# Dynamic convolution spread through the attention loop, image by image, in an eight-core megakernel

**Profile.** One profiled execution on the slowest core, in us unless ns is written; L12 is line 12 of the kernel. 1 busy time (PEld: TensorE's weight loads), 2 busy tenths in 40 slices (PEclk: granted clock), 3 DMA queues, 4 the chain that ended last, 5 costly groups with the idle time before them and its releaser, 6 DMA issues.

```text
span 576.1 us, 7267 instructions; the slowest of 8 cores (567.3 to 576.1 us)
## 1 busy us (share of the span) xinstructions
PE 424.0 (74%) x2449; PEld 303.9 (53%) x2449; DVE 389.0 (68%) x866; ACT 215.1 (37%) x445; POOL 148.3 (26%) x190
## 2 busy tenths in 40 slices
PE   2264968999788889899987689954527552865997
PEld 1221333739766656577765567754413142443797
DVE  3699574665286667867676877878886898764342
ACT  1242331111226456778755101000417760553332
POOL 4220020303002200543354744464400063100000
PEclk9755879797859889999997679987655767667699
DMA  5300002569777636650044408592000017500000
GB/s 124 99 1 0 2 0 65 183 215 267 239 187 206 153 93 135 138 141 2 3 152 142 133 14 252 146 248 101 1 1 1 0 38 182 165 0 1 1 1 15
DMA packets 38791, 55.39 MB, mean 96 GB/s; under 512 B 6572, under 2 KB 34706, under 8 KB 37730
## 3 DMA queue, kind: packets, MB, share of 16 engines
q1 hardware_dynamic: 36320, 52.93, 33.1%
q10 hardware_dynamic: 2434, 1.99, 1.3%
HBM read 37.42 MB, written 12.44 MB: 87 GB/s over the span
## 4 chain that ended last, share of the span: by engine, by line
PE 42%; DVE 26%; DMA 11%; SPq 9%; issue 5%; ACT 5%; POOL 1%; ACTq 0%; DVEq 0%; POOLq 0%
DMA q_slot<-nmx_rows 6%; PE ps L1188 4%; SPq L575 3%; PE ps L1428 3%; PE ps L931 3%; PE ps L1080 3%; PE ps L1418 3%; PE ps L1172 3%; DMA arena<-in_L_ffn_b_dram 3%; SPq L563 2%; PE ps L949 2%; DVE arena L2236 2%; PE ps L1119 2%; PE ps L962 2%; DVE arena L2095 2%
## 5 line engine op out<-in xcount | busy, mean ns | idle before, releaser
L1792 DVE TENSOR_REDUCE nmx<-ps 128x2 f32<-128x512 f32 x96 | 63.6, 679 | 35.8 <-PE ps L931 35.5
L1452 ACT ACTIVATE arena<-ps 128x512 f32<-128x512 f32 x96 | 55.9, 589 | 49.1 <-PE ps L949 48.6
L949 PE MATMUL ps<-q_slot,k_slot 114*128 114x256 f32 x192 | 44.9, 319 | 9.1 <-DMA q_slot<-nmx_rows 8.1
L931 PE MATMUL ps<-k_slot,q_slot 112*128 112x256 f32 x192 | 46.4, 337 | 3.3 <-DMA q_slot<-arena 3.3
L931 PEld LDWEIGHTS ps<-k_slot,q_slot 112*128 112x128 f32 x192 | 33.7, 216 | 11.6 <-issue 8.0
L949 PEld LDWEIGHTS ps<-q_slot,k_slot 114*128 114x128 f32 x192 | 31.1, 201 | 15.8 <-DMA q_slot<-nmx_rows 9.8
L840 POOL TENSOR_TENSOR arena<-arena 96x256 f32<-96x256 f32 x30 | 20.7, 727 | 53.4 <-ACT arena L1595 53.4
L2095 DVE TENSOR_TENSOR arena<-arena 128x1728 f32<-128x1728 f32 x16 | 31.7, 1990 | 3.1 <-DMA arena<-v_rows 3.0
L1119 PE MATMUL ps<-arena,wqkv 96*96 96x512 f32 x64 | 32.5, 672 | 1.6 <-issue 1.6
L962 PE MATMUL ps<-arena 128*17 128x256 f32 x384 | 27.3, 405 | 0.0
L1134 PE MATMUL ps<-arena,rel_bd 96*96 96x128 f32 x128 | 24.7, 371 | 3.2 <-DVE arena L1977 3.2
(11 more groups left out here) (335 smaller groups left out, 1003.4 us busy)
## 6 DMA issues: line engine op xcount, KB each, us to landing
arena<-v_rows SPq DMA_DIRECT2D x16, 864.0 KB, 7.8
k_slot<-scr_k_top SPq DMA_DIRECT2D x12, 192.0 KB, 3.8
q_slot<-scr_q_top SPq DMA_DIRECT2D x12, 192.0 KB, 4.6
arena<-in_L_ffn_w_dram SPq DMA_DIRECT2D x1, 2304.0 KB, 13.1
q_slot<-arena SPq DMA_DIRECT2D x18, 96.0 KB, 2.5
res<-in_x_dram SPq DMA_DIRECT2D x4, 384.0 KB, 6.5
k_slot<-arena SPq DMA_DIRECT2D x8, 192.0 KB
v_rows<-arena SPq DMA_DIRECT2D x8, 192.0 KB, 2.4
```

The lines of the kernel that those rows point to most:

```text
L931: last = nc.tensor.matmul(ps[:, SCORE_BANKS[j % 3], st * S:(st + 1) * S], q[0:-2, st * P:(st + 1) * P], k[0:-2, :], start=True, stop=True)
L949: last = nc.tensor.matmul(ps[:, 2 + i % 2, tt * S:(tt + 1) * S], k[:, tt * P:(tt + 1) * P], q[:, :], start=True, stop=True)
L1452: nc.scalar.activation(probs[:, i % 8, :], ps[:, 2 + i % 2, :], ACT.Exp).then_inc(a.p_ready, 1)
L1792: vec.tensor_reduce(mine, ps[:, SCORE_BANKS[j % 3], :].rearrange("p (t s) -> p t s", s=S), AX, ALU.max, negate=True).then_inc(a.mx_ready, 1)
```

**Old kernel.**

| what | value |
|---|---|
| median of three runs | 578.14 us |
| the profiled execution | 578.2 us, span 576.1 us of core 1 |
| spans of the cores | 567.3 to 576.1 us, mean granted clock 0.804 to 0.827 |
| TensorE, VectorE, ScalarE, GpSimd busy over the span | 74%, 68%, 37%, 26% |
| L1452 exponentials | 96 at 589 ns |
| L1595 taps on ScalarE | 60 at 497 ns |
| L2095 weighing a window | 16 at 1990 ns |
| L2103 window sum on VectorE, in 180 to 345 us | 6 at 1635 ns |
| L1215 value product, in 180 to 345 us | 40 records, 358 to 379 ns |
| load of the feed-forward's weights on the chain, 377.02 us on | 14.58 us |

**Task.**

```python
x = x + _L1_conv_ref(_gn(x), ...)                      # attention, 12 heads of 16, 256 tokens
t = _to_tokens(x)
t = t + _L2_attn_ref(_ln_t(t), ...)                    # dynamic convolution
t = t + _L2_ffn_ref(_ln_t(t), ...)                     # quantised feed-forward, ranges over all images

def _sdconv(query, dw_w, pw_w, pw_b, ak_w, ak_b, pt_w, pt_b):     # H = 12, K = 9
    dw = depthwise_conv(x, dw_w)                       # nine taps over the tokens
    pw = jnp.einsum('bhil,hoi->bhol', dwg, pw_w).reshape(b, d, l) + pw_b[None, :, None]
    conv_attn = key_conv_attn * query
    kern = jnp.einsum('blhi,hki->blhk', ca, ak_w) + ak_b.reshape(H, K)
    w = jax.nn.softmax(kern, axis=-1)
    v = query @ pt_w.T + pt_b
    out = jnp.einsum('blkhd,blhk->blhd', winh, w).reshape(b, l, d)   # nine shifted copies of v
```

**Patch.** All of an image's convolution now has fixed steps in the loop, twelve steps after the image before: norm at 31 + 12b (it was 42), taps at 34 and 35, products from 37 to 41, gate at 42, kernels at 44, softmax up to 47, weighing in six thirds at 48 to 54 and the sums on GpSimd at 51 and 55. The loop is run 56 steps past the last head instead of 15, and the list behind it is gone. ScalarE multiplies four taps instead of six and TensorE five instead of three, for images 0 to 6; image 7 has all nine on TensorE, uses bank 0, and its steps follow each other more closely. The row sums of images 0 to 6 are left to GpSimd alone, those of image 7 to TensorE. The score banks are two instead of three, since bank 7 is given to the convolution. Windows, padded queries and kernels live in rings of two images. The last image's statistics are taken behind the first seven images' norm of the feed-forward.

```diff
-        SCORE_BANKS = (0, 1, 7)
-        TAIL = 15
-
-        NORM_AT, TAPS_AT, POINT_AT = 42, 45, 64
-        TAP_ADDS = KC * SPREAD // 2 + 2 * KC
+        SCORE_BANKS, SUM_BANKS = (0, 1), (2, 3)
+        TAIL = 56
 
         LAST_STEP = NB * NH + TAIL
-        KERN_AT = (85, 103)
-        VALUES_AT = (84, 87, 92, 98)
-        HALVES_AT = (92, 95, 102, 105)
-        MERGE_AT = (90,)
-        CONV_PARTS = 3
-        CONV_BANK, KERN_BANK = {5: 0, 6: 0}, (0, 0, 1, 0)
...
-        SUMMED = 5
-        SLIDING = [("stats", 7)]
...
+
+        def each(at, last=None):
+
+            return tuple(at + b * NH for b in range(NB - 1)) + ((at + (NB - 1) * NH if last is None else last),)
+
+        LAST = (NB - 1) * NH
+        VARIANCE_AT, POWER_AT, NORM_AT = each(29, LAST + 28), each(30, LAST + 28), each(31, LAST + 29)
+        TURN_AT, COPY_AT = each(32, LAST + 29), each(33, LAST + 29)
+        VALUES_AT, VALUES_COPY_AT = each(35, LAST + 30), each(36, LAST + 31)
+        TAPS_AT, ADDS_AT = (34, 35), 36
+        CONV_AT = (each(37, LAST + 31), each(39, LAST + 32), each(40, LAST + 33), each(41, LAST + 34))
+        GATE_AT, KERN_AT, MAXIMA_AT, EXP_AT, SOFTMAX_AT = 42, 44, 45, 46, 47
+        WEIGH_AT = ((48, 49, 50), (51, 52, 54))
+        SUM_AT = (51, 55)
+        PE_SUM_AT, PE_COPY_AT = (LAST + 51, LAST + 55), (LAST + 52, LAST + 56)
+        STATS_AT = tuple(69 + b * NH for b in range(NB - 2)) + (LAST + 57,)
+        RANGES_AT, QUANTISE_AT = (LAST + 33,), (LAST + 57,)
+        FIRST_ROWS_AT, FIRST_POWERS_AT = (LAST + 58,), (LAST + 58,)
+        EACH_WEIGH = KW // len(WEIGH_AT[0])
+
+        def conv_bank(b):
+
+            return 0 if b == NB - 1 else 7
...
 
             sp.wait_ge(rest_stored, 16 * 4)
-            for b in range(3, NB):
+            def load_image(b):
+
                 sp.wait_ge(att.st_ready, NH * (b - 2))
                 load_parts(sp, b, k_slot[b % 3], K_PARTS)
                 load_parts(sp, b, q_slot[b % 3], Q_PARTS)
...
-            def store_values(b):
-
+            def move_values(b):
+
+
+                r, uses = b % RING, b // RING
                 sp.wait_ge(sp_vpad, b + 1)
-                sp.dma_start(v_rows[b * SP_ + PAD:b * SP_ + PAD + S, :].rearrange("(t p) c -> p t c", p=P), v_tok[:, b % 2, :, :])\
-                  .then_inc(v_stored[b % 2], 16)
-
+                sp.dma_start(v_rows[b * SP_ + PAD:b * SP_ + PAD + S, :].rearrange("(t p) c -> p t c", p=P), v_tok[:, r, :, :])\
+                  .then_inc(v_stored[r], 16)
+                sp.wait_ge(v_stored[r], 16 * (uses + 1))
+                for st in range(OWN):
+                    if uses:
+                        sp.wait_ge(sp_added, SUM_STEPS * (OWN * (b - RING) + st) + WINDOW_READ)
+                    sp.dma_start(windows[r][st].rearrange("p k c -> p (k c)"),
+                                 bass.AP(v_rows.tensor, (b * SP_ + st * P) * C, [[C, P], [1, KW * C]])).then_inc(v_loaded[OWN * r + st], 16)
 
             sp.wait_ge(v_padded, 16 * 2)
+            load_image(3)
+            load_image(4)
             for b in range(NB):
-                store_values(b)
-                if b:
-                    sp.wait_ge(v_stored[(b - 1) % 2], 16 * ((b - 1) // 2 + 1))
-                    for half in (2 * b - 2, 2 * b - 1):
-                        load_windows(half)
-            load_weights()
-            sp.wait_ge(v_stored[(NB - 1) % 2], 16 * (NB // 2))
-            for half in (2 * NB - 2, 2 * NB - 1):
-                load_windows(half)
+                if b + 5 < NB:
+                    load_image(b + 5)
+                if b == NB - 2:
+                    load_weights()
+                move_values(b)
...
-                for k in range(SPREAD, KW):
-                    pool.tensor_scalar(merged[:, kc, k - SPREAD, :], pw_t[:, kc, :], dw_sb[:, kc, k:k + 1], None, ALU.mult)
-            pool.wait_ge(v_padded, 16 * 2)
+                for k in range(KW):
+                    last = pool.tensor_scalar(merged[:, kc, k, :], pw_t[:, kc, :], dw_sb[:, kc, k:k + 1], None, ALU.mult)
+            last.then_inc(sp_merged, 1)
...
             def add_taps(b):
 
+                if b == NB - 1:
+                    return
+                n, half = TAP_ADDS * b, SPREAD // 2
                 pool.wait_ge(sp_taps, b + 1)
-                half, wide = SPREAD // 2, KC * SPREAD // 2
                 for kc in range(KC):
-                    for n in range(half):
-                        pool.tensor_tensor(taps[:, kc, n, :], taps[:, kc, n, :], taps[:, kc, half + n, :], ALU.add).then_inc(sp_depth, 1)
-                norm_power(b + 2)
-                pool.wait_ge(sp_depth, TAP_ADDS * b + wide)
+                    for k in range(half):
+                        pool.tensor_tensor(taps[kc][:, k, :], taps[kc][:, k, :], taps[kc][:, half + k, :], ALU.add).then_inc(sp_depth, 1)
+                after(pool, sp_kern, b + 1 - RING)
                 for kc in range(KC):
-                    pool.tensor_tensor(taps[:, kc, 0, :], taps[:, kc, 0, :], taps[:, kc, 1, :], ALU.add).then_inc(sp_depth, 1)
-                pool.wait_ge(sp_depth, TAP_ADDS * b + wide + KC)
-                for kc in range(KC):
-                    pool.tensor_tensor(catt[0:CH, kc, b * S:(b + 1) * S], taps[:, kc, 0, :], taps[:, kc, 2, :], ALU.add).then_inc(sp_depth, 1)
-
-            for b in range(SPREAD_BATCHES):
-                add_taps(b)
-
-            def sum_values(half):
-
-                b = half // 2
-                if half % 2 == 0:
+                    pool.wait_ge(sp_depth, n + half * (kc + 1))
+                    pool.tensor_tensor(catt[0:CH, kc, b % RING * S:(b % RING + 1) * S], taps[kc][:, 0, :], taps[kc][:, 1, :], ALU.add).then_inc(sp_depth, 1)
+
+            def sum_values(b, st):
+
+                if b == NB - 1:
                     return
-                first, second = (res[:, 2 * b + st, :] for st in range(2))
-                window, n = windows[half % 4], adds(b)
-                pool.wait_ge(sp_used, half + 1)
-                pool.wait_ge(sp_added, n)
-                pool.tensor_tensor(gsum, window[:, 0:4, :], window[:, 4:8, :], ALU.add).then_inc(sp_added, 1)
+
+                n, window, row = SUM_STEPS * (OWN * b + st), windows[b % RING][st], res[:, OWN * b + st, :]
+                pool.wait_ge(sp_used, OWN * b + st + 1)
+                after(pool, sp_added, n)
+                pool.tensor_tensor(gsum[:, 0:2, :], window[:, 0:2, :], window[:, 4:6, :], ALU.add).then_inc(sp_added, 1)
+                pool.tensor_tensor(gsum[:, 2:4, :], window[:, 2:4, :], window[:, 6:8, :], ALU.add).then_inc(sp_added, 1)
                 pool.wait_ge(sp_added, n + 1)
                 pool.tensor_tensor(gsum[:, 0, :], gsum[:, 0, :], window[:, 8, :], ALU.add).then_inc(sp_added, 1)
-                if b < SUMMED:
-                    pool.wait_ge(sp_sum, b + 2)
-                    pool.tensor_tensor(first, osum, first, ALU.add).then_inc(sp_added, 1)
-                pool.wait_ge(sp_added, n + 2)
+                pool.wait_ge(sp_added, n + 3)
                 pool.tensor_tensor(gsum[:, 0:2, :], gsum[:, 0:2, :], gsum[:, 2:4, :], ALU.add).then_inc(sp_added, 1)
-                n = adds(b + 1)
-                pool.wait_ge(sp_added, n - 2)
+                pool.wait_ge(sp_added, n + 4)
                 pool.tensor_tensor(gsum[:, 0, :], gsum[:, 0, :], gsum[:, 1, :], ALU.add).then_inc(sp_added, 1)
-                pool.wait_ge(sp_added, n - 1)
-                pool.tensor_tensor(second, gsum[:, 0, :], second, ALU.add).then_inc(sp_added, 1)
-
-
-            for half in range(len(HALVES_AT)):
-                sum_values(half)
-            norm_power(NB - 1)
-            follow(slide=sum_values)
-            norm_powers(ln2f, NB - 1)
+                pool.wait_ge(sp_added, n + 5)
+                pool.tensor_tensor(row, gsum[:, 0, :], row, ALU.add).then_inc(sp_added, 1)
+
+            beside = hooks((POWER_AT, norm_power), (ADDS_AT, add_taps), *((SUM_AT[st], lambda b, st=st: sum_values(b, st)) for st in range(OWN)),
+                           (FIRST_POWERS_AT, lambda _: norm_powers(ln2f, NB - 1)))
+            for i in range(LAST_STEP):
+                for work, n in beside.get(i, ()):
+                    work(n)
             pool.wait_ge(ln2f.veps_ready, ln2f.index + 2)
             pool.tensor_tensor(rstd[:, 2 * NB - 2:], veps[:, 2 * NB - 2:], negh[:, 0:2], ALU.pow).then_inc(ln2f.rstd_ready, 1)
...
-                    after(pe, a.mx_ready, j - 2)
+                    after(pe, a.mx_ready, j - 1)
                     q, k = queries(b, j % NH), keys(b, j % NH)
                     for st in range(2):
-                        last = nc.tensor.matmul(ps[:, SCORE_BANKS[j % 3], st * S:(st + 1) * S], q[0:-2, st * P:(st + 1) * P], k[0:-2, :],
+                        last = nc.tensor.matmul(ps[:, SCORE_BANKS[j % 2], st * S:(st + 1) * S], q[0:-2, st * P:(st + 1) * P], k[0:-2, :],
                                                 start=True, stop=True)
```

(264 more changed lines are left out.)

141 lines of the change are left out of this document (47 added, 94 removed).

**Effect.** Run time went up by 3.9%.

The changed kernel takes 601.9 us (median of four runs, 599.02 to 610.88), against 578.3 us for the kernel before measured beside it: the ratio is 1.039 (95% interval 1.035 to 1.044), so it is slower by about 23 us. 556 us had been forecast. The profiled execution has a span of 600.1 us on core 0.

What follows compares the result with a forecast made beforehand. Attention was taken as bound by TensorE, the convolution behind it by hand-overs. Loop growth and a shorter stretch behind put the next norm near 387 us, 22 sooner; ten VectorE sums of 1.64 us fall away: 556 us, 540 to 573.

Steps and rivals of the forecast that it cites:

- An image in the loop takes 21 us: Attention loop, twelve heads: about 17 us before; TensorE and VectorE then need 19 to 20 us, 21 with short stalls.
- Attention ends near 330 us: End of the attention loop: last product near 330 us, against near 312 us in the kernel before.
- 57 us from there to the next norm: Between attention's end near 330 us and the next norm near 387: images 6 and 7 remain; 97 us before.
- the 12 us for turning and norm of the last image: Behind attention, first of the listed costs for images 6 and 7: turning and norm, 12 us.
- the four remaining terms: Behind attention: convolution to weights 13 us, weighing and sums 10, other image's and weight ranges' share about 12, quantising 8.
- Four to five images at 21 instead of 17 us: Attention loop: growth over some four to five images, put at 18 to 22 us.
- the five terms behind attention: Images 6 and 7: turning and norm 12 us, convolution 13, weighing and sums 10, other shares about 12, quantising 8.
- Two score banks as a short stall: Attention loop: two score banks counted among the short stalls that bring an image from 19 to 20 us to 21.
- The strongest way to the other side: Loop: VectorE waits for windows, powers, kernels; 26 us an image, attention ends at 347, norm 412, total 581; slower: chance 0.07.
- The direction: Whole kernel: faster with a chance of 0.90, the next norm starting 22 us sooner.

**Why the prediction was wrong.**

**The main cause.** The changed kernel is slower (601.9 against 578.3 us) because the window sums, which GpSimd now makes alone and beside the running heads of attention, hold VectorE's short operations on SBUF until an instruction of GpSimd ends, and VectorE's norm is what TensorE waits for in every image. With nothing changed but the width of those sums (8 of 192 channels) the kernel fell from 601.9 to 569.2 us, which is 9 us under the kernel before. With the cut sums plus 32 short additions an image, so that GpSimd was even busier than in the changed kernel, it took 573.6 us: most of the cost is in long instructions on GpSimd, and little in a long queue. Of the 33 us between the two kernels 20 lie within the heads, 10 between the last exponential and the next norm, and 3 to 4 ahead of the first window sum, which the sums do not explain. The Trainium skill, page "SBUF — State Buffer", section "Who interferes with whom", states that VectorE and GpSimd share one pair of SBUF ports, that a VectorE instruction with two SBUF inputs contends for it with a GpSimd instruction that reads SBUF, that a scalar operation in a two-port mode does too, that the second to issue then fully blocks, and that a reduction on Trainium2 never contends. The trace agrees in these numbers: from the kernel with short sums to the changed one the scalar part of the maxima's split went from 171 to 798 ns and ended, where it met a window sum, 0.02 to 0.08 us behind the end of an addition; the two-input part went from 167 to 588 ns; the maxima's reduction, which reads PSUM, took 686 and 685 ns. Which mode the scalar operation ran in is not visible in a trace.

**What the weighing adds.** With VectorE weighing one of 16 channels and the sums whole the kernel took 579.1 us, also 23 us less than the changed one. Of this only 6 us lie within the heads, where an image still took 27.0 us; 12 us lie behind them, between the last exponential and the next norm (68.0 instead of 80.3 us). There VectorE's weighing is on the chain, and the sums make it longer: a third of a weighing took 1008 ns beside the full sums and 799 beside the short ones.

**How 4 us of holding became 6 us an image.** The held operations add about 4 us an image to VectorE (8.3 us in 60, in which two images pass). TensorE's wait for the norm grew from 1.2 to 4.5 us an image, and behind such a wait the granted clock of a 6 us stretch was 0.57, where the kernel with short sums had 1.00; the transpositions took 1.09 us instead of 0.64. So the image took 28.3 us instead of 22.4.

**Step by step.**

- *An image in the loop takes 21 us: each engine's work added up, the largest taken, and short stalls on top.* This is the step that failed. With the sums cut the same loop measured 22.4 us, so the work was sized about right; the sum treated GpSimd as free beside VectorE and gave its window sums, some 10 us of GpSimd an image, no price. The changed kernel measured 28.0 to 28.6 us an image once the sums ran. The trace of the kernel before already had the sign: the scalar part of the split of the maxima had a median of 172 ns, 1418 ns at the most, and a mean of 284 in 180 to 310 us, and VectorE's norm a mean of 470 ns in 240 to 270 us against a median of 371.
- *Attention ends near 330 us.* It was to follow from 21 us an image. Its last product ended at 357.3 us; with the sums cut it ended at 331.7, so the forecast of it fell with the step above.
- *57 us from there to the next norm.* Mis-sized: 74 us in the changed kernel and still 65 with the sums cut. The term that was off is the 12 us for turning and norm of the last image. Its norm was transposed 30 us behind the last product of attention, since the taps of images 5 and 6 and window sums of images 4 and 5 still stood on GpSimd in front of the last two powers; with the sums cut it was 22 us. The rest was close: 44 us from that transposition to the next norm, against 43 us for the four remaining terms.
- *The sums as written.* Two do not come out. Four to five images at 21 instead of 17 us are 16 to 20 us, not 18 to 22. And the five terms behind attention (12, 13, 10, 12 and 8 us) add up to 55 us, where the forecast used 57; its slower rival, with the norm at 412 us, used 55. Both slips are 2 us, small beside the miss of 46.
- *Two score banks as a short stall.* Right: the kernel before with two banks instead of three is 3 us slower (581.1 against 577.9).
- *The strongest way to the other side* was named with the right shape, VectorE held up in every image, but with the wrong sources (windows, powers, kernels) and 26 us an image as its price, 581 us. The measured 28.3 us came from operations that were themselves longer. No way to a slower kernel through lengthened operations was considered.
- *The direction.* A shorter stretch behind attention was forecast and came (97 to 74 us), but attention ended 45 us later where 18 had been counted.

The changed kernel with the sums cut still took 569.2 us where 556 was forecast for the whole; the stretch behind attention, 65 us where 57 was counted, makes up 8 of these 13 us. Attention ended 2 us later than counted (331.7 instead of 330), and the part behind the next norm's first copy was 3 us longer than in the kernel before (169.6 against 166.6 us), which the forecast had left unchanged; its cause was not traced. Whether the length of an instruction or the data it moves sets the hold was not separated.

**What to carry to other kernels.**

Idle time of GpSimd is not free room when VectorE sets the pace with short operations on SBUF: before moving work there, compare the mean of such an operation with its median, and see whether its long cases end with a GpSimd instruction. If GpSimd must work beside such a loop, short instructions cost little: here 4 us for a queue as busy, where the same sums in long ones cost some 30. What an engine's work costs is worth reading by stage: less weighing on VectorE won 1.3 us an image within the heads and 12 us behind them. A wait of 4 to 5 us on TensorE is paid twice, once idle and once in the clock behind it.

**What was not expected.**

An 8-number VectorE operation took up to 1967 ns beside GpSimd additions of about 1 us each. One that began at 280.38 was released neither when the running GpSimd instruction ended (280.93) nor before the next, which began at 280.90, had ended at 281.90: a hold can last over more than one of GpSimd's instructions when they follow each other closely. GpSimd loses time beside VectorE too: one of its additions over 128x384, mostly 0.99 us, took 1.54 us where VectorE had begun a weighing 0.02 us before it (254.69 and 254.71 us), and in the kernel before with added GpSimd work 16 additions took 11.49 us beside VectorE's 18 short products and 9.26 us in an earlier image. And taking 3.7 us an image of weighing out of VectorE, busy 80% of the loop, shortened an image by only 1.3 us, while a cut on GpSimd, busy half of the time, shortened it by 5.9.
